# Reordering moved steps on four queues of a 32-head linear-attention kernel

## The chip, the cores and the metric

One core of a Trainium2 chip runs the whole program. The time is device microseconds of one execution; the kernel before took 1068.86 us in the median of three runs (1068.38 to 1069.27). Engines are written as in the profile: PE multiplies, DVE, ACT and POOL work element by element, and SP issues most transfers.

## The reference, cut to what matters

The input is 2 sequences of 512 tokens with 512 channels. It is layer-normalised to `xn`; the output is `x + attention(xn) + experts(xn)`.

```python
qkv = silu(xn @ qkv_w.T)                    # 32 heads of 128, q, k and v
for blk in blocks:                          # linear attention with decay, kv is the running state
    scores = (cq @ ck.T) * diag_decay
    out = scores @ cv + (cq * q_decay) @ kv
    kv = kv * block_decay + (ck * k_decay).T @ cv
attn = attn * rsqrt(mean(attn * attn, -1) + eps) * norm_w
y = (sigmoid(xn @ gate_w.T) * attn) @ out_w.T
# beside it: xn @ W_base.T + b_base + a mixture of 8 rank-16 experts, top 2 of them
```

Every product must be good to fp32: each operand is split in a high part (fp32r) and a low part (whole minus high), and a product is three matmuls (high by high, low by high, high by low).

## The kernel before, in words

**Tiling.** Heads are taken four at a time, in eight passes of `body(g)`: g = 0 is written out as the first, 1 to 6 are a hardware loop, 7 is the last ("final") and has its own order on every engine. A body has eight *steps* s = 0 to 7 (head s // 2, sequence s % 2) and eight *units* of projection (`V1, V2, QK1, QK2, G23, QK3, QK0, G01`: values, queries and keys, gates). Each unit is computed as seven products of half size (a Strassen-like scheme) into the PSUM banks p, q and r, and ACT and DVE put the parts together.

**One attention step**, in the order in which its data goes:

- PE `scores(s)` writes `score`; DVE `mask(s)` multiplies by a decay table; ACT `probs(s)` makes the high part `p_hi`, DVE `probs_lo(s)` the low one.
- ACT `keys(s)` scales the turned keys `keys_t`; PE `state(s)` multiplies them with the values into `side`; ACT `state_high(s)` and DVE `state_low(s)` split that into `state_hi` and `state_lo`; PE `inter(s)` multiplies the state with the queries, again into `side`.
- DVE `fade_cross(s)` multiplies that by the `fade` table which SP loaded; PE `attend(s)` writes `att`; DVE `add_cross(s)` adds the two; ACT `squares(s)` squares; POOL `add_square(s)` sums; DVE `gate_att(s)` gates; ACT `gated_hi(s)` and DVE `gated_lo(s)` split it for PE `output(t)`, whose 128x512 tiles DVE `add_out(t)` adds up in `acc`.

**Weights.** SP loads raw weights into two slots (`load_rows`, `load_v`) once the unit that held the slot is split (`unit_taken(g, i)` waits for its low part). POOL `combine(i)` forms sums of them, ACT `weight(i, j)` makes the high part `w_hi` of piece j, POOL `low(i, j)` the low part `w_lo`; `out_weight(k)` and `out_low(k)` do the same for the output weights, `wo_hi` and `wo_lo`. DVE `lo(i, c)` makes the low part of what came out of bank c (`q_lo`, `k_lo`).

**The end.** In the final body PE runs `output(8)` (which needs `out_low(1)`), `inter(7)`, a product of `G01`, `rms(0, 0)`, `output(9)`, `attend(7)`, `output(10)`, a product, then `rms(1, 1)`, eight matmuls with one column each that need POOL's `add_square(7)`. POOL also adds the bias to the residual tiles `y` (`add_bias(b, u)`), which SP loads with `load_y`: tiles (1, 0) of that list, those of `add_bias(0, 1)`, once `scores(7)` is done, the next pair once `inter(7)` is done.

**What sets the order.** Nothing is scheduled at build time: each engine runs its list top to bottom, as the lists of calls in `body` have it, and a semaphore wait stops everything behind it on that engine. PE's list is the same in both kernels. In it, `scores(2)` is followed by a product, `output(-1)` and `state(2)`; `state(5)` by a product, `output(6)`, `inter(5)`, `attend(5)`; `state(7)` by a product, `output(8)`, `inter(7)`.

Of the kernel before, what the change touches and what calls it, by code (L numbers as in the profile page):

```python
# [31 lines left out]
V1, V2, QK1, QK2, G23, QK3, QK0, G01 = range(UNITS)  # L32
# [63 lines left out]
def build(nc, x, w_chunks, norm_w, a_router, b_base, slopes, out):  # L96
# [7 lines left out]
    with ctx:  # L104
# [176 lines left out]
        def _(sp):  # L281
            def load_rows(slot, first, second):

                for r, q in enumerate((first, second)):
                    sp.dma_start(raw[slot][:, 2 * r:2 * r + 2, :], w_chunks[bass.ds(q, 1)].rearrange("a p (c n) -> (a p) c n", c=2)).then_inc(raw_in[slot], 16)
# [15 lines left out]
            def load_fade(head):  # L301

                at_least(sp, cross_made, 2 * head)
                sp.dma_start(fade[:], near_dram[bass.ds(head, 1), 0:1].rearrange("a p n -> (a p) n").to_broadcast([P, HALF])).then_inc(fade_in, 16)
# [20 lines left out]
            def unit_taken(g, i):  # L325

                sp.wait_ge(wlo[3], unit(g, i) + 1)
# [23 lines left out]
            def body(g, first=False, final=False):  # L351
# [8 lines left out]
                load_rows(0, 20 * g + 8, 20 * g + 9)  # L360
                unit_taken(g, QK2)
                load_rows(1, 20 * g + 13, 20 * g + 17)
                load_fade(4 * g + 1)
# [71 lines left out]
        def _(pool):  # L435
# [44 lines left out]
            def body(g, first=False, final=False):  # L480
# [12 lines left out]
                def out_low(k):  # L493
                    pool.wait_ge(wohi, 2 * g + k + 1)
                    pool.tensor_tensor(wo_lo[:, :, :].rearrange("p a n -> p (a n)"), raw[0][:, :, :].rearrange("p a n -> p (a n)"),
                                       wo_hi[:, :, :].rearrange("p a n -> p (a n)").bitcast(F32), ALU.subtract).then_inc(wolo, 1)
# [23 lines left out]
                def add_square(s):  # L520
                    if first and s < 0:
                        return
                    N = STEPS * g + s
                    pool.wait_ge(squared, N + 1)
                    at_least(pool, summed, N)
                    pool.tensor_tensor(sum_sq[:, s % 2, :], sum_sq[:, s % 2, :], square[:], ALU.add).then_inc(summed, 1)  # L526

                if final:
# [40 lines left out]
                    add_square(5)  # L569
                    out_low(1)  # L570
                    add_square(6)
                    add_bias(0, 1)
# [92 lines left out]
        def _(act):  # L665
# [101 lines left out]
            def body(g, first=False, final=False):  # L767
# [91 lines left out]
                if final:  # L859
# [59 lines left out]
                    keys(2)  # L919
                    weight(G23, 1)  # L920
                    probs(2)
                    weight(G23, 3)
# [55 lines left out]
                    state_high(5)  # L978
# [5 lines left out]
                    silu(QK3, "r")  # L984
                    whole(QK3, "r")
# [12 lines left out]
                    squares(6)  # L998
                    keys(7)
                    gated_hi(6)  # L1000
                    probs(7)
                    state_high(7)
                    copy_m1(G01)
                    copy_u2(G01)
                    squares(7)
# [66 lines left out]
                keys(2)  # L1072
                weight(G23, 1)
                probs(2)
                weight(G23, 3)
# [53 lines left out]
                state_high(5)  # L1129
# [5 lines left out]
                silu(QK3, "r")  # L1135
                whole(QK3, "r")
# [16 lines left out]
                silu(QK0, "q")  # L1153
                keys(7)
                gated_hi(6)
                hi(QK0, "q")
                probs(7)
                state_high(7)
# [4 lines left out]
                silu(QK0, "r")  # L1163
                weight(NEXT + V1, 2)
# [4 lines left out]
                weight(NEXT + V2, 1)  # L1169
                copy_u2(G01)  # L1170
                squares(7)
# [128 lines left out]
        def _(dve):  # L1300
# [52 lines left out]
            def body(g, first=False, final=False):  # L1353
# [206 lines left out]
                if final:  # L1560
# [88 lines left out]
                    state_low(5)  # L1649
                    gated_lo(4)  # L1650
                    lo(QK3, "x")
                    lo(QK3, "q")
                    add_out(6)
                    fade_cross(5)
                    lo(QK3, "r")
# [140 lines left out]
                state_low(5)  # L1796
                gated_lo(4)
                lo(QK3, "x")
                lo(QK3, "q")
                add_out(6)  # L1800
                fade_cross(5)
                lo(QK3, "r")
# [19 lines left out]
                state_low(7)  # L1822
                add_out(8)
                lo(QK0, "x")
                fade_cross(7)
# [603 lines left out]
```

## Time and profile before

| | |
|---|---|
| median of three runs | 1068.86 us |
| profiled execution, its own time | 1069.27 us |
| its span (first to last instruction) | 1067.5 us |
| PE busy | 1057.5 us, 99% |
| ACT, DVE, POOL busy | 678.7, 644.8, 633.1 us (64, 60, 59%) |
| idle time of PE with a named releaser | 3.2, 2.4, 0.3, 0.2 and 0.2 us |
| mean granted TensorE clock | 0.997 |

The profiled execution is one of the three timed ones, and 1.8 us of its time lie outside the span. A body of the loop lasts some 125.5 us. Matmuls are pipelined: a 128x512 matmul is shown as some 0.39 us long while the next one starts 0.23 us after it, so PE counts as busy through waits shorter than the overlap, and the start times tell more than the busy share.

### The profile page before, as it was taken

How to read it: one execution, taken by the hardware profiler on the slowest of the kernel's cores; microseconds unless marked ns; L12 is line 12 of the kernel's file. 1: busy time of each engine (PE TensorE's matmuls, PEld its weight loads, DVE VectorE, ACT ScalarE, POOL GpSimd, SP SyncE). 2: the span in 40 equal slices, each digit the busy share in tenths (PEclk: the TensorE clock that was granted, in tenths of full speed). 3: DMA queues.
4: the chain of work that ended last, by engine and by line, in shares of the span. 5: the costliest groups of instructions: out<-in, count | busy, mean ns of one | idle time of the engine just before them, and what ended most of it. 6: DMA issues, size and time to landing. Idle time of an engine off the chain costs nothing.

```text
span 1067.5 us, 20381 instructions
## 1 busy us (share of the span) xinstructions
PE 1057.5 (99%) x6290; PEld 937.9 (88%) x6290; DVE 644.8 (60%) x1196; ACT 678.7 (64%) x1465; POOL 633.1 (59%) x626
## 2 busy tenths in 40 slices
PE   8999999999999999999999999999999999999997
PEld 7998889888898889988899888988889888998897
DVE  6866564656546575565746656465655647456566
ACT  9677565766567575675757656576666757567631
POOL 5558573674737646475645846376474755548554
PEclk9999999999999999999999999999999999999998
DMA  8223222131213222122211312223130322123232
GB/s 302 84 56 92 57 65 60 54 86 45 62 54 97 68 62 59 44 79 59 64 55 54 89 39 61 59 68 91 38 89 14 105 59 64 56 59 89 65 105 80
DMA packets 124579, 77.10 MB, mean 72 GB/s; under 512 B 82784, under 2 KB 104544, under 8 KB 124512
## 3 DMA queue, kind: packets, MB, share of 16 engines
q1 hardware_dynamic: 124224, 75.84, 24.9%
q8 instruction: 22, 0.36, 0.1%
q10 hardware_dynamic: 288, 0.52, 0.1%
q14 instruction: 45, 0.37, 0.1%
HBM read 63.23 MB, written 13.11 MB: 72 GB/s over the span
## 4 chain that ended last, share of the span: by engine, by line
PE 95%; DVE 1%; POOL 1%; DMA 1%; issue 1%; ACT 1%; SPq 0%; DVEq 0%; ACTq 0%; POOLq 0%
PE bank_q L1932 8%; PE bank_q L1933 8%; PE bank_q L1934 8%; PE bank_r L1932 6%; PE bank_p L1933 6%; PE bank_p L1934 6%; PE bank_p L1932 6%; PE bank_r L1933 6%; PE bank_r L1934 6%; PE outp L1932 5%; PE outp L1933 5%; PE outp L1934 5%; PE att L2037 4%; PE side L2018 3%; PE score L1992 3%; PE att L2043 3%
## 5 line engine op out<-in xcount | busy, mean ns | idle before, releaser
L475 POOL TENSOR_TENSOR w_lo<-combo,w_hi 128x768 fp32r<-128x768 f32 (+1 forms) x128 | 165.0, 1297 | 121.6 <-ACT w_hi L671 121.5
L475 POOL TENSOR_TENSOR w_lo<-raw,w_hi 128x256 fp32r<-128x256 f32 (+1 forms) x128 | 131.3, 1029 | 84.7 <-ACT w_hi L671 83.5
L526 POOL TENSOR_TENSOR sum_sq<-sum_sq,square 128x512 f32<-128x512 f32 x64 | 82.8, 1293 | 100.2 <-ACT square L849 100.2
L1500 DVE TENSOR_TENSOR acc<-acc,outp 128x512 f32<-128x512 f32 x116 | 79.1, 682 | 63.9 <-PE outp L1934 63.9
L1932 PE MATMUL bank_q<-c_hi,w_hi 128*128 128x512 f32 x276 | 108.5, 393 | 0.0
L1933 PE MATMUL bank_q<-c_lo,w_hi 128*128 128x512 f32 x276 | 107.9, 391 | 0.0
L1934 PE MATMUL bank_q<-c_hi,w_lo 128*128 128x512 f32 x276 | 107.8, 391 | 0.0
L1932 PE MATMUL outp<-wo_hi,g_hi 128*128 128x512 f32 x250 | 98.3, 393 | 0.2
L1933 PE MATMUL outp<-wo_lo,g_hi 128*128 128x512 f32 x250 | 97.9, 392 | 0.0
L1934 PE MATMUL outp<-wo_hi,g_lo 128*128 128x512 f32 x250 | 97.5, 390 | 0.0
L671 ACT ACTIVATE w_hi<-combo 128x768 fp32r<-128x768 f32 (+1 forms) x128 | 81.0, 634 | 21.1 <-issue 11.2
L465 POOL TENSOR_TENSOR combo<-raw 128x256 f32<-128x256 f32 x64 | 47.6, 744 | 74.7 <-DMA raw<-w_chunks 71.8
L1330 DVE TENSOR_TENSOR xs<-bank_r,xs 128x512 f32<-128x512 f32 x64 | 44.1, 690 | 77.5 <-ACT xs L671 56.1
L849 ACT ACTIVATE square<-att 128x512 f32<-128x512 f32 x64 | 38.3, 598 | 70.2 <-DVE att L1427 70.2
L671 ACT ACTIVATE xs<-bank_q 128x512 f32<-128x512 f32 x64 | 38.1, 596 | 56.4 <-PE bank_q L1934 56.4
L1932 PE MATMUL bank_p<-b_hi,w_hi 128*128 128x512 f32 x184 | 73.7, 400 | 0.0
L671 ACT ACTIVATE p_hi<-score 128x512 fp32r<-128x512 f32 x64 | 38.4, 601 | 54.3 <-DVE score L1401 33.4
L1933 PE MATMUL bank_p<-b_lo,w_hi 128*128 128x512 f32 x184 | 71.9, 391 | 0.0
L1934 PE MATMUL bank_p<-b_hi,w_lo 128*128 128x512 f32 x184 | 71.9, 391 | 0.0
L671 ACT ACTIVATE w_hi<-raw 128x256 fp32r<-128x256 f32 (+1 forms) x128 | 66.2, 524 | 8.7 <-PE bank_p L1934 6.9
L1324 DVE TENSOR_TENSOR bank_q<-bank_q,xs 128x512 f32<-128x512 f32 x64 | 44.4, 694 | 40.5 <-ACT xs L671 23.3
L1336 DVE TENSOR_TENSOR bank_r<-bank_r,ys 128x512 f32<-128x512 f32 x64 | 44.1, 688 | 39.3 <-PE bank_r L1934 39.3
(321 smaller groups left out, 3467.7 us busy)
## 6 DMA issues: line engine op xcount, KB each, us to landing
raw<-w_chunks SPq DMA_DIRECT2D x165, 256.0 KB, 3.3
keys_dram<-cross SPq DMA_DIRECT2D x192, 32.0 KB, 1.6
keys_t<-keys_dram SPq DMA_DIRECT2D x96, 64.0 KB, 2.4
near_dram<-near SPq DMA_DIRECT2D x2, 2048.0 KB, 9.7
table<-near_dram SPq DMA_DIRECT2D x32, 128.0 KB, 2.0
fade<-near_dram SPq DMA_DIRECT2D x32, 128.0 KB, 2.9
y<-x SPq DMA_DIRECT2D x8, 256.0 KB, 2.9
out<-acc SPq DMA_DIRECT2D x7, 256.0 KB, 2.1
```

The lines of the kernel that those rows point to most:

```text
L465: pool.tensor_tensor(combo[:, 0, :], r[:, 2, :], r[:, 3, :], ALU.add).then_inc(combos, 1)
L475: pool.tensor_tensor(piece(w_lo[i % 2], j), piece_source(i, j), piece(w_hi[i % 2], j).bitcast(F32), ALU.subtract).then_inc(wlo[j], 1)
L526: pool.tensor_tensor(sum_sq[:, s % 2, :], sum_sq[:, s % 2, :], square[:], ALU.add).then_inc(summed, 1)
L671: return act.activation(out_, in_, ACT.Copy, **kw)
L1324: dve.tensor_tensor(bq, bq, xs[:], ALU.add).then_inc(u2_made, 1)
L1330: dve.tensor_tensor(xs[:], br, xs[:], ALU.add).then_inc(c22_made, 1)
L1336: dve.tensor_tensor(br, br, ys[:], ALU.add).then_inc(c12_made, 1)
L1500: dve.tensor_tensor(tile, tile, outp, ALU.add).then_inc(acc_done, 1)
L1932: pe.matmul(out_, a_hi, b_hi, start=start, stop=False, skip_group_check=True)
L1933: pe.matmul(out_, a_hi, b_lo, start=False, stop=False, skip_group_check=True)
L1934: return pe.matmul(out_, a_lo, b_hi, start=False, stop=stop, skip_group_check=True)
L2037: return pe.matmul(att[:, a * HALF:a * HALF + HALF], v[r, b][:, a, e], p[:, a, :], start=a == 0 and v is v_hi and p is p_hi, stop=last, sk ...
```

## The change

Nothing is added or removed, and no wait or operand is different. Ten calls stand at another place in the lists of ACT, DVE, POOL and SP.

- SP, every body: `load_fade(4g+1)`, which waits for `fade_cross(1)`, now stands ahead of the wait for unit `QK2` and of the two loads into slot 1 (the raw weights of `G23`).
- ACT, every body: `keys(2)` after `weight(G23, 1)` and `probs(2)`; `state_high(5)` six calls later, after `silu(QK3, "r")`; `gated_hi(6)` ahead of `keys(7)`; `squares(7)` one call earlier.
- ACT, all but the final body: `state_high(7)` five calls later, after `silu(QK0, "r")`.
- DVE, every body: `state_low(5)` after the low parts of `gated_lo(4)`, `lo(QK3, "x")` and `lo(QK3, "q")`; `lo(QK3, "r")` ahead of `fade_cross(5)`.
- DVE, all but the final body: `state_low(7)` after `add_out(8)` and `lo(QK0, "x")`.
- POOL, final body: `add_bias(0, 1)` ahead of `out_low(1)`, `add_square(6)`.

```diff
 # SP, body
                 load_rows(0, 20 * g + 8, 20 * g + 9)
+                load_fade(4 * g + 1)
                 unit_taken(g, QK2)
                 load_rows(1, 20 * g + 13, 20 * g + 17)
-                load_fade(4 * g + 1)
                 move_keys(g, 3)
 # POOL, final body
                     add_square(5)
+                    add_bias(0, 1)
                     out_low(1)
                     add_square(6)
-                    add_bias(0, 1)
                     add_bias(0, 0)
 # ACT, bodies (the final one alike, apart from what is named above)
                 weight(QK2, 4)
-                keys(2)
                 weight(G23, 1)
                 probs(2)
+                keys(2)
                 weight(G23, 3)
...
                 squares(4)
-                state_high(5)
                 silu(QK3, "x")
                 hi(QK3, "x")
                 gated_hi(4)
                 silu(QK3, "q")
                 hi(QK3, "q")
                 silu(QK3, "r")
+                state_high(5)
                 whole(QK3, "r")
...
                 silu(QK0, "q")
+                gated_hi(6)
                 keys(7)
-                gated_hi(6)
                 hi(QK0, "q")
                 probs(7)
-                state_high(7)
                 silu(QK0, "x")
                 weight(NEXT + V1, 1)
                 hi(QK0, "x")
                 weight(NEXT + V1, 3)
                 silu(QK0, "r")
+                state_high(7)
                 weight(NEXT + V1, 2)
...
                 hi(QK0, "r")
                 weight(NEXT + V2, 1)
+                squares(7)
                 copy_u2(G01)
-                squares(7)
 # DVE, bodies
                 make_c12(QK3)
-                state_low(5)
                 gated_lo(4)
                 lo(QK3, "x")
                 lo(QK3, "q")
+                state_low(5)
                 add_out(6)
+                lo(QK3, "r")
                 fade_cross(5)
-                lo(QK3, "r")
...
                 make_c12(QK0)
-                state_low(7)
                 add_out(8)
                 lo(QK0, "x")
+                state_low(7)
                 fade_cross(7)
```

ACT's list in the loop body before, around step 5. `square` is `squares(4)`, `state_hi` is `state_high(5)`, the two `k_all` are the silus of banks x and q, `g_hi` is `gated_hi(4)`, `bank_r` is the silu of bank r:

```order
L849 ACTIVATE square<-att 128x512
L671 ACTIVATE state_hi<-side 128x128
L718 ACTIVATE k_all<-xs 128x512
L671 ACTIVATE k_hi<-k_all 128x256
L671 ACTIVATE g_hi<-att,norm_now 128x512
L718 ACTIVATE k_all<-bank_q 128x512
L671 ACTIVATE k_hi<-k_all 128x256
L718 ACTIVATE bank_r<-bank_r 128x512
```

And ACT's list in the changed kernel, at the same place:

```order
L849 ACTIVATE square<-att 128x512
L718 ACTIVATE k_all<-xs 128x512
L671 ACTIVATE k_hi<-k_all 128x256
L671 ACTIVATE g_hi<-att,norm_now 128x512
L718 ACTIVATE k_all<-bank_q 128x512
L671 ACTIVATE k_hi<-k_all 128x256
L718 ACTIVATE bank_r<-bank_r 128x512
L671 ACTIVATE state_hi<-side 128x128
```

Six instructions that were behind the copy of the state now stand ahead of it.

DVE's list in the loop body, around step 7. `state_lo` is `state_low(7)`, `acc` is `add_out(8)`, the first `k_lo` after it is `lo(QK0, "x")`:

```order
 L1336 TENSOR_TENSOR bank_r<-bank_r,ys 128x512
-L1412 TENSOR_TENSOR state_lo<-side,state_hi 128x128
-L1493 REGISTER_ALU
-L1500 TENSOR_TENSOR acc<-acc,outp 128x512
-L1349 TENSOR_TENSOR k_lo<-k_all,k_hi 128x256
+L1493 REGISTER_ALU
+L1500 TENSOR_TENSOR acc<-acc,outp 128x512
+L1349 TENSOR_TENSOR k_lo<-k_all,k_hi 128x256
+L1412 TENSOR_TENSOR state_lo<-side,state_hi 128x128
 L1420 TENSOR_TENSOR cross<-side,fade 128x256
```

The low part of the state now stands behind the addition of an output tile and a low part of the keys.

POOL's list at the end of the final body. `y` is `add_bias`, `wo_lo` is `out_low(1)`, `sum_sq` is `add_square(5)` and then `add_square(6)`:

```order
 L526 TENSOR_TENSOR sum_sq<-sum_sq,square 128x512
-L495 TENSOR_TENSOR wo_lo<-raw,wo_hi 128x1024
-L526 TENSOR_TENSOR sum_sq<-sum_sq,square 128x512
-L507 TENSOR_TENSOR y<-y,base_b 128x512 x6
+L507 TENSOR_TENSOR y<-y,base_b 128x512 x2
+L495 TENSOR_TENSOR wo_lo<-raw,wo_hi 128x1024
+L526 TENSOR_TENSOR sum_sq<-sum_sq,square 128x512
+L507 TENSOR_TENSOR y<-y,base_b 128x512 x4
```

Two of the eight additions of the bias moved ahead of the low part of the output weights.

## Rows read from the trace of the kernel before

**Rows 1.** Page, part 1: busy time, share of the span, instructions.

```profile
PE 1057.5 (99%) x6290; PEld 937.9 (88%) x6290; DVE 644.8 (60%) x1196; ACT 678.7 (64%) x1465; POOL 633.1 (59%) x626
```

**Rows 2.** Waits of PE: who ended them; us in total, times, longest.

```profile
PE side L2105 <- POOL sum_sq L526: 3.2, 1, 3.2
```

**Rows 3.** Timeline of ACT, step 5: start us, us, engine, line, tiles [idle before].

```profile
254.78 0.28 ACT L671 ACTIVATE state_hi<-side 128x128 fp32r<-128x128 f32 x1
254.95 0.62 ACT L718 ACTIVATE k_all<-xs 128x512 f32<-128x512 f32 x1
...
257.45 0.58 ACT L718 ACTIVATE bank_r<-bank_r 128x512 f32<-128x512 f32 x1
```

**Rows 4.** Timeline of DVE, step 5.

```profile
256.64 0.28 DVE L1412 TENSOR_TENSOR state_lo<-side,state_hi 128x128 fp32r<-128x128 f32 x1
256.83 0.74 DVE L1446 SCALAR_TENSOR_TENSOR g_lo<-att,norm_now,g_hi 128x512 fp32r<-128x512 f32 x1
```

**Rows 5.** Timeline of PE, step 5.

```profile
257.35 0.28 PE L1932 MATMUL side<-q_hi,state_hi 128*128 128x256 f32 x1
...
257.83 0.48 PE L2037 MATMUL att<-p_hi,v_hi 128*128 128x256 f32 x2
```

**Rows 6.** Timeline of DVE, step 7.

```profile
271.44 0.70 DVE L1440 SCALAR_TENSOR_TENSOR att<-tanh_g,att 128x512 f32<-128x512 f32 x1 [0.66 <-ACT square L849]
...
276.56 0.69 DVE L1500 TENSOR_TENSOR acc<-acc,outp 128x512 f32<-128x512 f32 x1 [0.79 <-PE outp L1934]
277.17 1.55 DVE L1349 TENSOR_TENSOR k_lo<-k_all,k_hi 128x256 fp32r<-128x256 f32 x1
```

**Rows 7.** DVE busy with `k_lo` in seven stretches, one a body.

```profile
151.70:152.30 0.60, 0.48 (x1) 1.00 0.00 0
...
sum 7.70, DVE 6.88; mean DVE 0.98
```

**Rows 8.** Timeline of PE, step 7.

```profile
273.18 0.60 PE L2018 MATMUL side<-v,keys_t 128*128 128x128 f32 x4
...
276.36 0.28 PE L1932 MATMUL side<-q_hi,state_hi 128*128 128x256 f32 x1
```

**Rows 9.** Timeline of ACT, step 7.

```profile
271.79 0.69 ACT L671 ACTIVATE keys_t<-keys_t,k_fade_now 128x128 f32<-128x128 f32 x2
272.37 0.69 ACT L671 ACTIVATE g_hi<-att,norm_now 128x512 fp32r<-128x512 f32 x1
```

**Rows 10.** Timeline of SP around its loads for `G23`.

```profile
198.63 2.10 SPq L285 DMA_DIRECT2D raw<-w_chunks  x4
204.99 0.33 SPq L304 DMA_DIRECT2D fade<-near_dram  x1
```

**Rows 11.** Tile `raw`, 195 to 206 us: its four loads' landing times.

```profile
DMA to landing us min/median/max: 2.8/3.1/3.9
```

**Rows 12.** Timeline of ACT, step 2.

```profile
207.74 0.63 ACT L671 ACTIVATE keys_t<-side,k_fade_now 128x128 f32<-128x128 f32 x2
```

**Rows 13.** Timeline of PE, step 2.

```profile
210.39 0.60 PE L2018 MATMUL side<-v,keys_t 128*128 128x128 f32 x4
```

**Rows 14.** Timeline of POOL at the end.

```profile
1019.98 2.40 POOL L495 TENSOR_TENSOR wo_lo<-raw,wo_hi 128x1024 fp32r<-128x1024 f32 x1 [1.11 <-ACT wo_hi L671]
...
1033.21 7.96 POOL L507 TENSOR_TENSOR y<-y,base_b 128x512 f32<-128x512 f32 x6 [6.00 <-DMA y<-x]
...
1044.59 1.25 POOL L526 TENSOR_TENSOR sum_sq<-sum_sq,square 128x512 f32<-128x512 f32 x1
```

**Rows 15.** Timeline of SP at the end.

```profile
1027.79 6.58 SPq L323 DMA_DIRECT2D y<-x  x6
```

**Rows 16.** Timeline of PE at the end.

```profile
1031.63 0.40 PE L1932 MATMUL outp<-wo_hi,g_hi 128*128 128x512 f32 x1
```

**Rows 17.** Stretches at the end: us, busy by engine, granted clock, DMA share, GB/s.

```profile
1045.90:1047.60 1.70, 1.70 (x8) 1.70 (x9) 1.51 (x3) 0.00 (x0) 0.00 (x0) 0.50 0.00 0
1047.60:1051.50 3.90, 3.90 (x16) 3.71 (x17) 2.48 (x6) 0.00 (x0) 1.02 (x1) 0.51 0.35 134
```

More of the change, by code:

```diff
@@ L1071, in body @@
                 weight(QK2, 4)
-                keys(2)
                 weight(G23, 1)
                 probs(2)
+                keys(2)
                 weight(G23, 3)
@@ L1128, in body @@
                 squares(4)
-                state_high(5)
                 silu(QK3, "x")
@@ L1135, in body @@
                 silu(QK3, "r")
+                state_high(5)
                 whole(QK3, "r")
@@ L1153, in body @@
                 silu(QK0, "q")
+                gated_hi(6)
                 keys(7)
-                gated_hi(6)
                 hi(QK0, "q")
                 probs(7)
-                state_high(7)
                 silu(QK0, "x")
@@ L1169, in body @@
                 weight(NEXT + V2, 1)
+                squares(7)
                 copy_u2(G01)
-                squares(7)
                 copy_u3(G01)
@@ L1795, in body @@
                 make_c12(QK3)
-                state_low(5)
                 gated_lo(4)
@@ L1799, in body @@
                 lo(QK3, "q")
+                state_low(5)
                 add_out(6)
+                lo(QK3, "r")
                 fade_cross(5)
-                lo(QK3, "r")
                 add_cross(5)
```

## The prediction

> **What bounds the kernel now.** I read the page first: PE is busy 99% of the span, and no other engine is above 64% [rows 1]. So time goes only where PE is kept waiting, and what PE does is the same in both kernels. The waits of PE come next: the one wait of note in which a moved call has a part is 3.2 us near the end, for POOL's `sum_sq` [rows 2]. It has a follow-up that the stretches show: behind the wait PE ran eight one-column matmuls for 1.7 us, and the granted clock was 0.50 in that stretch and 0.51 in the 3.9 us after it, the lower of TensorE's two levels (1.2 and 2.4 GHz) [rows 17]. At most 3.2 us, and what the slow clock took, can be won there. Everything else that the change can do is to make PE wait where it doesn't now. So the work is to take each moved call, find in the timeline when PE wants its result, and when the result will be there. I count times in the loop body of 180 to 306 us and take the other bodies as alike.
>
> The sum is made against the profiled execution's own 1069.27 us (span 1067.5 and 1.8 outside), which is 0.4 above the median.
>
> **Step 5: `state_high(5)` and `state_low(5)`.** Before, ACT copied the state at 254.78 and its next instruction began 0.17 later; the silu of bank r began at 257.45 [rows 3]. With the copy taken out, all of them come 0.17 earlier, the silu at 257.28; such an instruction takes its place for 0.60, so the copy now starts at 257.88 and ends at 258.16 (it takes 0.28). DVE has then done its three earlier low parts (`g_lo` at 256.64, the two of the keys at 257.3 and 257.6 to 258.05), and makes `state_lo` from 258.19 to 258.47. PE follows a semaphore by some 0.05 (my estimate, from instructions that start 0.02 to 0.1 behind their releaser in these timelines), so `inter(5)` starts at 258.52 instead of 257.35 [rows 5]: 1.2 us. One gain is set against it: before, `attend(5)` waited for `g_lo`, which stood behind `state_lo` on DVE [rows 4], and started at 257.83, where three matmuls 0.12 apart behind 257.35 would have had it at 257.71. That 0.1 and the slow start behind it, 0.2 together, are gone. Net 1.0 a body, in eight bodies: **8.0 us**. Bounds 0.8 to 1.3 each, 6.4 to 10.4.
>
> **Step 7: `keys(7)`.** `gated_hi(6)` now stands ahead of it and waits for DVE's gating, which ends at 271.44 + 0.70 = 272.14 [rows 6]. It takes its place for 0.57, so the keys run at 272.74 instead of 271.79 [rows 9] and end 0.95 later, at 273.43 instead of 272.48. PE wanted them at 273.18 [rows 8]: `state(7)` at 273.48, 0.3 late.
>
> **Step 7: `state_low(7)`.** This is the costly one, because it closes a ring through PE. `state_lo` now stands behind `add_out(8)`, and that waits for PE's `output(8)`, the last thing that PE does before `inter(7)`, which waits for `state_lo`. So PE must stand still for as long as DVE takes. In the trace: `inter(7)` began at 276.36 [rows 8] while the last matmul of `output(8)` was still draining, and `add_out(8)` began at 276.56; `k_lo` began 0.61 later [rows 6]. `k_lo` took 0.98 in the mean of seven bodies, from 0.48 in the first [rows 7] to 1.55 in this one [rows 6]. Then `state_lo`, 0.28, and 0.05 to PE. From 276.56: 0.61 + 0.98 - 0.08 (the next instruction starts that much before the end of one) + 0.28 + 0.05 = 1.84, so `inter(7)` at 278.40, 2.0 us late. The copy on ACT, `state_high(7)`, is moved too, but ends near 276.7, inside that wait. Bounds by the shortest and the longest `k_lo`: 1.5 to 2.6.
> With the keys' 0.3: 2.3 a body, in seven bodies (the final one keeps its order here): **16.3 us**; bounds 7 x 1.5 = 10.5 (the keys hidden) and 7 x 3.0 = 21.
>
> Why `k_lo` takes 0.48 in one body and 1.55 in another is a rule of the Trainium skill, "SBUF — State Buffer", section "Who interferes with whom": a VectorE instruction with two SBUF inputs and a GpSimd one that reads SBUF take turns, whole instruction by whole instruction, and whoever starts second waits. `k_lo` has two SBUF inputs, and POOL makes `w_lo` there, so the trace agrees. By that rule the sum would rise with each `w_lo` that DVE meets at its start; the effect is already in the seven bodies' mean.
>
> **Step 2: the load of the fade.** SP now waits for `fade_cross(1)` before it loads the raw weights of `G23`. The fade went out at 204.99, while the four weight loads went out from 198.63 on, 0.53 apart, the last two of them those of `G23` [rows 10]. Now these two follow the fade, at 205.6 and 206.15. The four landed 2.8 to 3.9 after their issue, 3.1 in the median [rows 11]: 209.25, at worst 210.05. On ACT `weight(G23, 1)` waits for them, now ahead of the keys: it starts at 209.3, `probs(2)` 0.35 later, `keys(2)` 0.5 after that at 210.15, and with their 0.63 [rows 12] (at 207.74 before) they end at 210.8. PE wants them at 210.39 [rows 13]: 0.45 late. 8 x 0.45 = **3.6 us**. Bounds: 0 (the loads land by 208.8) to 8 x 1.3 = 10.4.
>
> **The end.** Before, POOL did `out_low(1)` at 1019.98 in 2.40 and only then waited for `y` [rows 14]. Now it waits first. SP issues those loads once `scores(7)` is done, from 1027.79 on [rows 15], and POOL's wait for them ended at 1033.21 [rows 14]. Two additions (7.96 / 6 = 1.33 each) and 2.40 for `wo_lo`: done at 1038.25. PE wants it at 1031.63 for `output(8)` [rows 16] and stands for 6.6 us. From there: the last pair of `y` is asked for behind `inter(7)`, 1.4 + 0.5 later at 1040.15 and 0.4 more, and lands 3.1 after that as the weights do [rows 11], near 1043.6; two additions to 1046.2, the power 1.0, two additions 2.5, the square 1.25: `add_square(7)` done at 1050.95 instead of 1045.84 [rows 14]. PE gets to `rms(1, 1)` by itself at 1045.9 - 3.2 + 6.6 = 1049.3 [rows 2, 17], and some 2 us later with the lower clock that a wait like this brings [rows 17]. Both ways it starts at about 1051, 5.1 later than before. Now the gain: with hardly a wait ahead of `rms(1, 1)` the 5.6 us at the lower clock behind it [rows 17] run at the higher, which saves 2 to 2.6. Net **+3 us**; bounds 0 (the wait is shorter) and 7 (both).
>
> **What costs nothing.** `lo(QK3, "r")` starts at the same time (its high part on ACT sets it); `fade_cross(5)` ends 1.3 later, in step with the later PE; `squares(7)` is then early and PE late.
>
> **Sum.** 8.0 + 16.3 + 3.6 + 3 = 30.9. 1069.3 + 30.9 = 1100.2; by the median, **1099.8 us**, 2.9% slower. All lower bounds: 6.4 + 10.5 + 0 + 0 = 17, 1086; all upper ones: 10.4 + 21 + 10.4 + 7 = 49, 1118.
>
> **Rivals.**
> 1. *The waits pay off.* The moves win the 3.2 us [rows 2], the 2.6 of slow clock, and 0.2 in eight bodies, 7.4 in all: 1061.5. For it: `squares(7)` comes sooner. Against it: it asks that POOL's `wo_lo` be done when PE reaches 1031.63 [rows 16], so that `y` lands by 1026.6, before it was even asked for at 1027.79 [rows 15]; and that DVE's `state_lo` not wait for `add_out(8)`, which its place in the list forbids. 3%.
> 2. *Nothing shows*, each late result meeting slack that I don't see: 1068.9. Against it: PE's start times at `inter(5)` and `inter(7)` have none [rows 5, 8]. 1%.
> 3. *The clock falls in every body.* After a wait at step 7 it goes to its lower level, as at the end [rows 17], at some 2 us a time in seven bodies: 30.9 + 14, 1114. The price is half of the 3.9 us at 0.51 [rows 17]. Against it: the wait there was 3.2 with 1.7 of near nothing behind; mine are 2. 7%.
> 4. *Short locks*: `k_lo` near 0.48 at its new place, the keys of steps 2 and 7 hidden: 17 + 3, 1089. Nothing sets POOL's phase, so 10%.
> 5. *Long locks*: DVE meets a `w_lo` each time, `k_lo` 1.6 or more, and the raw weights land at 3.9: 30.9 + 7 x 0.6 + 8 x 0.8 = 41.5, 1110. By the skill's rule this is how it goes wherever POOL is busy without a break. 12%.
> 6. *The sum as above*, 1093 to 1107: 67%.
>
> A change under 0.2% can't be told from none here. Faster 3%, same 1%, slower 96%. The range, with two cases in ten left out: 1088 to 1114 (on the upper side half of case 3, on the lower the first two and a part of 4).
>
> **What would show it.** In the profile after: PE's busy share down to some 96 or 97%; among PE's waits `side` for DVE `state_lo`, the largest, with `inter(7)` near 2 us seven times and `inter(5)` near 1.2 eight times; `side` for ACT `keys_t` at `state(2)`, small; `outp` for POOL `wo_lo` once, 6 to 7 us; none or little for `sum_sq`. ACT shows `w_hi` waiting for raw weights by DMA at step 2. I would be wrong if `state_low(7)` were followed at once by `inter(7)` with PE not waiting, or if the clock were at its lower level inside the bodies.

## The result, and the profile after

| | before | changed |
|---|---|---|
| median of three runs | 1068.86 us (1068.38 to 1069.27) | 1109.2 us (1107.92 to 1111.37) |
| profiled execution, its span | 1069.27, 1067.5 | 1107.44, 1105.6 |
| mean granted clock | 0.997 | 0.997 |

The ratio is 1.038, with a 95% interval of 1.0353 to 1.0408: 3.8% slower, where 2.9% was forecast. The time is inside the range of 1088 to 1114, and above the 1093 to 1107 to which the prediction gave 67%. The spread of the timed runs goes with the clock: the one of 1111.37 had 0.993 in the mean, the other two 0.997. Medians and ratios here leave out one execution, the profiled one of `x4_lo_only`, below, which took 1488.82 us at a granted clock of 0.655 in the mean, and no run shows why.

The page of the changed kernel, part 1, answers [rows 1]: the same 6290 matmuls, 7.0 us more of PE busy (part of which is matmuls shown longer behind a wait), and a share of 96%.

```profile
PE 1064.5 (96%) x6290; PEld 934.2 (85%) x6290; DVE 643.7 (58%) x1196; ACT 677.4 (61%) x1465; POOL 634.5 (57%) x626
```

The waits of PE in the changed kernel (who ended them: us in total, times, longest) answer [rows 2], where one wait of note stood:

```profile
PE side L1932 <- DVE state_lo L1412: 17.0, 15, 1.8
PE side L2018 <- ACT keys_t L671: 8.5, 15, 1.7
PE outp L1932 <- issue: 6.2, 1, 6.2
...
PE side L1999 <- DVE cross L1420: 1.6, 8, 0.2
PE bank_q L1932 <- ACT ys L671: 0.9, 1, 0.9
PE side L2105 <- POOL sum_sq L526: 0.6, 1, 0.6
```

Fifteen waits for `state_lo` are `inter(5)` in eight bodies and `inter(7)` in seven; `keys_t` is `state(2)` eight times and `state(7)` seven. The line with "issue" is `output(8)`: the view names no releaser, though the timeline further down shows POOL's `wo_lo` ending just ahead of it. And `cross` is a wait that no step of the prediction had.

These waits are smaller than what they cost, because a wait counts only from the end of the drawn-out last matmul. So I took the cost from start times: PE runs the same 6290 matmuls in the same order in both kernels, and where the distance between the start of one and of the next grew, time was lost. The growth, added up by place:

| place | forecast | measured |
|---|---|---|
| step 2, `state(2)` | 3.6 | 9.5 (1.9 in the first body, 1.0 to 1.2 in the others) |
| step 5, `inter(5)`, `attend(5)` | 8.0 | 6.9 (0.9 in seven bodies, 0.7 in the last) |
| step 6, turning the keys (`side<-ident,k_all`) | 0 | 3.4 (0.42 in each of eight: 0.37, and 0.05 of a slow start behind it) |
| step 7, `state(7)` | 2.1 | 3.0 (0.42 in each of seven) |
| step 7, `inter(7)` | 14.2 | 12.0 (1.6 to 2.1 in each of seven) |
| `output(10)`, two bodies | 0 | -0.7 |
| the end | 3 | 4.0 (+6.3 at `output(8)`, +1.7 of low clock behind it, +1.1 for `ys`; -2.6 of the wait for `sum_sq`, -2.5 of low clock behind that) |
| everywhere else | 0 | -0.1 |
| sum | 30.9 | 38.0, of a span that is 38.1 longer |

**Step 2**, changed kernel, timeline of SP, ACT and PE (start us, us, engine, line, tiles, [idle before and releaser]); it answers [rows 10, 12, 13]:

```profile
210.34 0.33 SPq L304 DMA_DIRECT2D fade<-near_dram  x1
210.93 0.86 SPq L285 DMA_DIRECT2D raw<-w_chunks  x2
...
215.21 0.42 ACT L671 ACTIVATE w_hi<-raw 128x256 fp32r<-128x256 f32 x1 [2.01 <-DMA raw<-w_chunks]
...
216.01 0.62 ACT L671 ACTIVATE keys_t<-side,k_fade_now 128x128 f32<-128x128 f32 x2
...
216.68 0.71 PE L2018 MATMUL side<-v,keys_t 128*128 128x128 f32 x4 [0.78 <-ACT keys_t L671]
```

The two raw loads now follow the fade. ACT stands 2.01 us for them, with the mask's product and the keys queued behind, and PE takes up `state(2)` 0.05 after the keys' end at 216.63.

**Steps 5 and 6**, changed kernel, timeline of PE, ACT and DVE; it answers [rows 3 to 5]:

```profile
264.78 0.39 PE L1932 MATMUL side<-q_hi,state_hi 128*128 128x256 f32 x1 [0.84 <-DVE state_lo L1412]
...
267.20 0.44 PE L1999 MATMUL side<-ident,k_all 128*128 128x128 f32 x2 [0.20 <-DVE cross L1420]
...
265.49 0.60 ACT L671 ACTIVATE q_hi<-bank_r 128x512 fp32r<-128x512 f32 x1 [0.34 <-PE side L1934]
...
264.43 0.29 DVE L1412 TENSOR_TENSOR state_lo<-side,state_hi 128x128 fp32r<-128x128 f32 x1
...
266.12 0.69 DVE L1349 TENSOR_TENSOR q_lo<-bank_r,q_hi 128x512 fp32r<-128x512 f32 x1 [0.81 <-ACT q_hi L671]
266.73 0.41 DVE L1420 TENSOR_TENSOR cross<-side,fade 128x256 f32<-128x256 f32 x1
```

`inter(5)` was over by 265.5, but `fade_cross(5)` (`cross`) begins at 266.73: DVE first waits for ACT's `q_hi` and makes `q_lo`. And ACT's `q_hi` had itself waited for the last matmul of `inter(5)` (`side L1934`), because `inter(5)` reads the `q_hi` that it overwrites. So this too is a chain from PE's own product back to PE: `inter(5)`, ACT's high part, DVE's low part, `fade_cross(5)`, the turning of the keys.

**Step 7**, changed kernel, timeline of PE and DVE; it answers [rows 6, 8]:

```profile
284.35 0.39 PE L1934 MATMUL outp<-wo_hi,g_lo 128*128 128x512 f32 x1
286.10 0.38 PE L1932 MATMUL side<-q_hi,state_hi 128*128 128x256 f32 x1 [1.36 <-DVE state_lo L1412]
...
284.77 0.69 DVE L1500 TENSOR_TENSOR acc<-acc,outp 128x512 f32<-128x512 f32 x1 [1.37 <-PE outp L1934]
285.38 0.47 DVE L1349 TENSOR_TENSOR k_lo<-k_all,k_hi 128x256 fp32r<-128x256 f32 x1
285.76 0.28 DVE L1412 TENSOR_TENSOR state_lo<-side,state_hi 128x128 fp32r<-128x128 f32 x1
```

This is the ring, read in five rows: PE's last matmul of `output(8)`, then DVE's addition of it, a low part, the low part of the state, and PE again 0.06 after that ends. DVE busy with that `k_lo`, in the seven bodies (stretch, busy; the last column before the sum is GB/s), answers [rows 7]:

```profile
155.28:155.97 0.69, 0.63 (x1) 1.00 0.00 0
...
675.08:676.06 0.98, 0.92 (x1) 1.00 0.02 8
...
sum 4.32, DVE 3.90; mean DVE 0.56
```

**The end**, changed kernel, timeline of POOL and PE, which answers [rows 14, 16]:

```profile
1067.10 2.48 POOL L507 TENSOR_TENSOR y<-y,base_b 128x512 f32<-128x512 f32 x2 [14.68 <-DMA y<-x]
1069.54 2.34 POOL L495 TENSOR_TENSOR wo_lo<-raw,wo_hi 128x1024 fp32r<-128x1024 f32 x1
...
1071.98 0.77 PE L1932 MATMUL outp<-wo_hi,g_hi 128*128 128x512 f32 x1 [6.18 <-issue]
```

And stretches of it (us, busy by engine, granted clock, DMA share, GB/s), which answer [rows 17]:

```profile
1064.00:1071.90 7.90, 1.80 (x16) 1.59 (x14) 1.47 (x4) 0.28 (x1) 4.80 (x4) 0.79 0.26 86
1071.90:1079.00 7.10, 7.02 (x38) 6.39 (x39) 2.78 (x5) 0.00 (x0) 3.82 (x4) 0.75 0.23 74
...
1087.00:1092.00 5.00, 5.00 (x38) 4.74 (x38) 3.38 (x9) 1.51 (x3) 2.17 (x2) 1.00 0.27 105
```

`wo_lo` ends at 1071.88 and PE starts at 1071.98. The clock fell in and behind this wait, and no longer behind `rms(1, 1)`: the last stretch has 1.00 where before it was 0.51.

### The profile page after: what moved, and what is told of

It is laid out like the page before. It is cut to its first block, busy times and chain, and to the rows that moved or that the text cites. A ratio compares the mean times of both kernels' runs of the same rounds, so it can differ in the third digit from the quotient of the medians.

```text
span 1105.6 us, 20381 instructions
## 1 busy us (share of the span) xinstructions
PE 1064.5 (96%) x6290; PEld 934.2 (85%) x6290; DVE 643.7 (58%) x1196; ACT 677.4 (61%) x1465; POOL 634.5 (57%) x626
## 4 chain that ended last, share of the span: by engine, by line
PE 84%; DVE 7%; issue 3%; ACT 3%; DMA 1%; POOL 1%; DVEq 0%; SPq 0%; ACTq 0%; POOLq 0%
PE bank_q L1932 7%; PE bank_q L1934 7%; PE bank_q L1933 7%; PE bank_p L1934 5%; PE bank_p L1933 5%; PE bank_p L1932 5%; PE outp L1932 5%; PE bank_r L1932 5%; PE outp L1933 5%; PE outp L1934 5%; PE bank_r L1933 5%; PE bank_r L1934 5%; PE att L2037 3%; PE side L2018 3%; PE score L1992 2%
## 5 line engine op out<-in xcount | busy, mean ns | idle before, releaser
L1934 PE MATMUL bank_q<-c_hi,w_lo 128*128 128x512 f32 x276 | 107.8, 391 | 0.0
L1934 PE MATMUL outp<-wo_hi,g_lo 128*128 128x512 f32 x250 | 97.9, 392 | 0.0
L671 ACT ACTIVATE w_hi<-raw 128x256 fp32r<-128x256 f32 (+1 forms) x128 | 66.1, 524 | 24.0 <-DMA raw<-w_chunks 17.2
L671 ACT ACTIVATE xs<-bank_q 128x512 f32<-128x512 f32 x64 | 38.1, 596 | 56.8 <-PE bank_q L1934 56.8
L1934 PE MATMUL bank_p<-b_hi,w_lo 128*128 128x512 f32 x184 | 72.0, 391 | 0.0
```

What stands on the lines that cost most here:

```text
L671: return act.activation(out_, in_, ACT.Copy, **kw)
L1934: return pe.matmul(out_, a_lo, b_hi, start=False, stop=stop, skip_group_check=True)
```

## The experiments

Each part was undone in the changed kernel (`x1`, `x2`, `x3`, `x7`, `x10`, and three at once in `x12`), or done alone in the kernel before (`x4`, `x5`, `x11`); `x6` moves one call to show the ring; `x8` and `x9` try to win the wait at the end. All ratios are to the kernel before on the same chip. A difference "less" or "more" is one of medians; the kernels ran on several chips, on which the kernel before had 1068.86 to 1069.49, and the interval of the changed kernel's ratio alone is 3 us to either side. So a difference of 3 or 4 us is hardly clear of the noise by the times, and its evidence is where the trace shows it.

### x1: the fade's load behind the raw weights again

```diff
-                load_fade(4 * g + 1)
                 unit_taken(g, QK2)
                 load_rows(1, 20 * g + 13, 20 * g + 17)
+                load_fade(4 * g + 1)
```

> The changed kernel with one part undone: SP again loads the fade behind the two loads of G23; the order on ACT (keys(2) last) stays. Theory (head of line on SP): state(2) waits 1.0 to 1.9 us in each body of the changed kernel, 9.5 in all, and that goes but for some 0.1 a body that the ACT order costs by itself, as keys(2) then end at about the moment PE wants them; 8 to 9.5 us faster than the changed kernel, about 1100. Rival (the order on ACT is the cost, the load is not): nearly all of it stays, 1107 to 1109.

Measured 1100.72 us (1099.64 to 1105.75), ratio 1.0314 (1.0288 to 1.034): 8.5 less than the changed kernel. Waits of PE in it:

```profile
PE side L1932 <- DVE state_lo L1412: 17.2, 15, 1.8
...
PE side L2018 <- ACT keys_t L671: 2.0, 9, 0.5
```

The waits for `keys_t` fell from 8.5 to 2.0, and those for `state_lo` stayed (17.0 and 17.2). `state(2)` is late in the first body alone, by 0.8 us; `keys(2)` behind `weight(G23, 1)` and `probs(2)` costs nothing in the other seven once the weights are there. So 8.7 of the 9.5 us are the place of one transfer in SP's list.

### x2: state_high(7) and state_low(7) back

```diff
                 make_c12(QK0)
+                state_low(7)
                 add_out(8)
                 lo(QK0, "x")
-                state_low(7)
```

(and `state_high(7)` ahead of `silu(QK0, "x")` on ACT)

> The changed kernel with state_high(7) and state_low(7) back at their places in the seven bodies that moved them. Theory (a ring through PE: state_low(7) behind add_out(8) behind output(8)): the jump of 1.6 to 2.1 us at inter(7) goes in seven bodies, 12.1 us, less 0.3 in two bodies where PE waited for add_out(9) before; 1097. Rival (a late engine: ACT or DVE are behind at that point anyway, since keys(7) are later): part of the wait stays as one for state_lo or att, 1102 or more.

Measured 1097.63 us (1096.49 to 1098.98), ratio 1.0266 (1.0249 to 1.0283): 11.6 less. Waits of PE in it:

```profile
PE side L2018 <- ACT keys_t L671: 9.0, 15, 1.8
...
PE side L1932 <- DVE state_lo L1412: 6.7, 8, 0.9
```

Seven waits for `state_lo` are gone, eight (`inter(5)`) are left, and no other wait in the bodies took their place. The two profiled executions differ by 8.5 us only: 12.1 are won at `inter(7)`, but the clock fell to 0.50 in the first body (87.8 to 91.2 us), which cost 1.6, and the wait at `output(8)` was 7.5 instead of 6.2. POOL cannot begin what PE waits for there before the last load of a pair of `y` has landed, 3.8 us after its issue in the changed kernel and 5.1 here; in the six traces with the changed end the wait was 5.9 to 7.5.

### x6: state_low(7) between add_out(8) and the low part of the keys

```diff
                 add_out(8)
+                state_low(7)
                 lo(QK0, "x")
-                state_low(7)
```

> The changed kernel with state_low(7) right behind add_out(8), so that lo(QK0, x) stands behind it. Theory (the ring through PE is the cost, the low part of the keys and its wait for POOL only the smaller part): inter(7) still waits, 1.2 us instead of 1.6 to 2.1; 7 x 0.4 + 0.6 for the two bodies where it was longer = 3.3 us faster than the changed kernel, about 1105. Rival (the low part of the keys is what costs, as the seven durations of the kernel before, up to 1.6 us, suggest): 7 us or more faster.

Measured 1105.52 us (1104.8 to 1105.92), ratio 1.0341 (1.0324 to 1.0358): 3.7 less. Waits of PE in it:

```profile
PE side L1932 <- DVE state_lo L1412: 13.9, 15, 1.1
```

`inter(7)` is now 1.14 us late in each of the seven bodies, where it was 1.52 to 1.98 (without the 0.1 right behind it): 3.3 us in all. With `x2` this splits the cost: 1.14 is the ring with `add_out(8)` in it, and the rest is the `k_lo`, 0.38 of it at its shortest, which is `k_lo` less its overlap.

### x3: add_bias(0, 1) behind out_low(1) again

```diff
                     add_square(5)
-                    add_bias(0, 1)
                     out_low(1)
                     add_square(6)
+                    add_bias(0, 1)
```

> The changed kernel with add_bias(0, 1) behind out_low(1) and add_square(6) again; squares(7) stays ahead of copy_u2(G01). Theory: the 6.3 us wait at output(8) goes, the end is then as before or better: a wait of some 2.4 us for ys, one of 1 us for sum_sq, the same sum as before, 4 us faster than the changed kernel, and up to 2.6 more if the clock does not fall there; 1102.5 to 1105. Rival (the wait at output(8) was paid by slack that came back at rms, so that undoing it gives little): 1107 to 1109.

Measured 1104.05 us (1101.83 to 1105.93), ratio 1.0335 (1.0318 to 1.0353): 5.2 less. Waits of PE in it:

```profile
PE bank_q L1932 <- ACT ys L671: 2.5, 1, 2.5
```

The 6.2 us wait at `output(8)` is gone. With it gone, another of the changed end shows: 2.5 us for `ys`, which is `copy_u2(G01)` on ACT, behind `squares(7)` now. In the profiled execution the clock never fell (its mean is 1.000), and that is the fastest of the four.

### x5: state_high(5) and state_low(5) alone, in the kernel before

```diff
 # ACT
-                state_high(5)
                 silu(QK3, "x")
...
                 silu(QK3, "r")
+                state_high(5)
 # DVE
-                state_low(5)
                 gated_lo(4)
                 lo(QK3, "x")
                 lo(QK3, "q")
+                state_low(5)
```

> The kernel before with state_high(5) and state_low(5) moved alone, fade_cross(5) ahead of lo(QK3, r) as before. Theory: inter(5) waits 1.0 and starts slow by 0.1, 0.2 comes back at attend(5): 0.9 a body, 7.1 in all, 1076, and no wait at the transposes of scores(6), as fade_cross(5) can run once inter(5) is done. Rival (the whole 1.2 to 1.3 a body of step 5 in the changed kernel comes from this move, lo(QK3, r) has no part in it): 1079.

Measured 1076.01 us (1075.25 to 1076.82), ratio 1.0069 (1.0052 to 1.0085): 7.0 more than before. Waits of PE in it:

```profile
PE side L1932 <- DVE state_lo L1412: 6.8, 8, 0.9
```

Each body loses 1.0 + 0.11 at `inter(5)` and gets 0.22 back at `attend(5)`. There is no wait at the turning of the keys, and the rival's 1079 did not come: that wait is the work of the other call.

### x4 and x11: lo(QK3, "r") ahead of fade_cross(5), alone, in the kernel before

```diff
                 add_out(6)
-                fade_cross(5)
                 lo(QK3, "r")
+                fade_cross(5)
```

> The kernel before with one move alone: lo(QK3, r) ahead of fade_cross(5), which I had put at nothing. Theory: lo(QK3, r) starts at 259.45 in the second body and fade_cross(5) behind it ends at 260.47, while PE wants to overwrite side with the transposes of scores(6) at 259.51, so PE waits 1.0 us in each of eight bodies: 1076 to 1077. Rival (it costs what it does in the changed kernel, 0.37 a body): 1072. Rival of the prediction (nothing): 1069.

Measured 1077.84 us, ratio 1.0075 (1.0057 to 1.0093), 8.9 more than before, where 7 to 8 was expected; neither rival came. Its trace is that of the one execution left out above and tells nothing of this wait, hence `x11`, the same kernel:

> The same kernel as x4_lo_only, for a trace of it: the kernel before with lo(QK3, r) ahead of fade_cross(5), alone. x4 timed 1077.8. My theory: each of eight bodies shows PE waiting about 1.0 to 1.1 us for fade_cross(5) at the transposes of step 6, because hi(QK3, r) on ACT comes that much after inter(5): 1077.8. Rival: the 8.9 us of x4 are the clock's: then the trace has less than 0.5 a body at that place and stretches at the lower clock.

Measured 1078.15 us (1077.14 to 1078.85), ratio 1.0083 (1.0068 to 1.0099). Waits of PE, and DVE's timeline in step 5:

```profile
PE side L1999 <- DVE cross L1420: 6.9, 8, 0.9
```

```profile
260.77 0.69 DVE L1349 TENSOR_TENSOR q_lo<-bank_r,q_hi 128x512 fp32r<-128x512 f32 x1 [0.61 <-ACT q_hi L671]
261.38 0.41 DVE L1420 TENSOR_TENSOR cross<-side,fade 128x256 f32<-128x256 f32 x1
```

Now the same place of the kernel before, whose rows the prediction did not use:

```profile
258.76 0.41 DVE L1420 TENSOR_TENSOR cross<-side,fade 128x256 f32<-128x256 f32 x1
259.45 0.69 DVE L1349 TENSOR_TENSOR q_lo<-bank_r,q_hi 128x512 fp32r<-128x512 f32 x1 [0.28 <-ACT q_hi L671]
```

```profile
259.51 0.38 PE L1999 MATMUL side<-ident,k_all 128*128 128x128 f32 x2
```

The cost could have been read there. `fade_cross(5)` ran first, ended at 259.17, and PE used its tile 0.34 later. Put behind `q_lo`, it starts 0.61 after 259.45, at 260.06, and ends at 260.47: PE at 260.53 instead of 259.51, 1.02 late. The trace shows 1.02 to 1.03 in all eight bodies, 8.2 us, and a fall of the clock only at the end, as before; so it is not the clock.

### x10: lo(QK3, "r") back, in the changed kernel

The same two lines, the other way round, in the changed kernel.

> The changed kernel with lo(QK3, r) behind fade_cross(5) again. The trace of the changed kernel shows the transposes of the scores of step 6 starting 0.37 us later than they would, once a body, which my prediction had at nothing. My theory: the low part stands in front of fade_cross(5) there and waits for ACT's high part, and without it that 0.37 goes in eight bodies: 1109.2 - 2.9 = 1106.3. Rival: the transposes wait for fade_cross(5) because its own input inter(5) is late, and the low part ahead of it fits in that gap: no change, 1109.

Measured 1105.59 us (1104.95 to 1106.71), ratio 1.0338 (1.0324 to 1.0352): 3.6 less, where 2.9 was expected, and no wait for `cross` is left: in the trace PE is 0.42 us earlier there in each of eight bodies, 3.4 in all. So the rival is out. The same two lines are worth 9 us in the kernel before and 3 to 4 here: in the changed kernel PE is itself late from `inter(5)` on, by 1.0, and DVE's detour is mostly beside that.

### x12: three parts back at once

The edits of `x1`, `x2` and `x3` together.

> The changed kernel with three parts put back at once: the fade's load on SP, state_high(7) and state_low(7), and add_bias(0, 1). What is left is step 5, keys(2) and keys(7) behind other work, gated_hi(6) and squares(7). My theory by the trace of the changed kernel: before 1068.9 + 7.1 (inter(5)) + 2.9 (transposes of step 6) + 0.8 (state(2) of the first body) + 2.1 (state(7)) = 1081.8, and the three parts taken from 1109.2 by what each alone gave back (8.5 + 11.6 + 5.2) say 1083.9: between 1080.5 and 1084.5. Rival: the waits hid each other, and with PE early again lo(QK3, r) costs its full 1.1 a body as in x4: 1086 or more.

Measured 1082.53 us (1079.47 to 1084.02), ratio 1.0114 (1.0098 to 1.013). Waits of PE in it:

```profile
PE side L1932 <- DVE state_lo L1412: 6.8, 8, 0.9
```

It lies between the two sums (1081.8 and 1083.9), so the three costs add up, as far as medians of four executions can say. The rival failed: the turning of the keys is 0.37 late in each body (0.42 with the slow start), as in the changed kernel. What keeps `lo(QK3, "r")` cheap is the late `inter(5)`, and step 5 was left as it was.

### x7: keys(7) ahead of gated_hi(6) again

```diff
                 silu(QK0, "q")
-                gated_hi(6)
                 keys(7)
+                gated_hi(6)
```

> The changed kernel with keys(7) ahead of gated_hi(6) again. Theory: the jump of 0.32 and 0.11 us at state(7) goes in seven bodies, 3.0 us, 1106. Rival (hidden: what comes back at state(7) is lost at inter(7), which waits for DVE): no change, 1109; but as inter(7) waits for output(8), which PE itself would run sooner, I hold this for unlikely.

Measured 1110.54 us (1108.82 to 1111.24), ratio 1.0384 (1.0367 to 1.0402): no gain, so my theory missed, and the rival that I held for unlikely was right. The 3.0 us at `state(7)` are won, and lost again at `inter(7)`. DVE busy with the `k_lo` of the ring, and the waits of PE, both of `x7`:

```profile
155.11:155.59 0.48, 0.42 (x1) 1.00 0.00 0
284.48:285.71 1.23, 1.17 (x1) 1.00 0.02 7
...
sum 7.08, DVE 6.67; mean DVE 0.95
```

```profile
PE side L1932 <- DVE state_lo L1412: 19.7, 15, 2.3
```

The mean `k_lo` is 0.95 instead of 0.56, and that is 2.8 us in seven bodies. DVE now reaches it earlier against POOL's `w_lo`. Timeline of the second body in `x7`:

```profile
284.13 1.27 POOL L475 TENSOR_TENSOR w_lo<-raw,w_hi 128x512 fp32r<-128x512 f32 x1
...
284.51 1.17 DVE L1349 TENSOR_TENSOR k_lo<-k_all,k_hi 128x256 fp32r<-128x256 f32 x1
...
285.94 0.58 PE L1932 MATMUL side<-q_hi,state_hi 128*128 128x256 f32 x1 [2.07 <-DVE state_lo L1412]
```

`k_lo` starts 0.38 into a `w_lo` that lasts till 285.40, and ends 0.28 after it. In the changed kernel it started at 285.38 while the `w_lo` at hand ended at 285.56, and took 0.47; the shortest of all its 62 took 0.41. The Trainium skill ("SBUF — State Buffer", "Who interferes with whom") has DVE and GpSimd take turns by whole instructions on the ports they share; here the trace agrees, with 0.41 for the shortest and 1.17 for one that began 0.38 into a `w_lo`. It is no matter of this body: in each of the seven bodies of `x7`, of the changed kernel and of the kernel before, the `k_lo` at this place began while POOL made a `w_lo` and ended 0.28 us after that `w_lo`. So its end is set by POOL, and when DVE comes to it 0.43 sooner, it ends no sooner: that is why the 3.0 us are lost again.

The trace of `x7` shows something else too. Its stretch right behind that wait:

```profile
286.00:290.00 4.00, 4.00 (x12) 3.33 (x13) 0.89 (x2) 1.27 (x3) 4.00 (x5) 0.58 0.23 29
```

The granted clock was 0.58 there: it fell behind `inter(7)`, and a second time in a later body, at 548.8 us. Each fall cost 1.6 us by the start times. In the changed kernel's trace it did not fall in a body. So 3.0 won at `state(7)`, 2.8 lost to `k_lo` and 3.2 to the clock: the profiled execution of `x7` is 3.6 us longer than that of the changed kernel, with 0.8 more of it at the end. All four executions of `x7` had a mean clock of 0.992 to 0.994; whether putting the keys back brings the falls, or they came by chance, is not shown.

### x8 and x9: the wait for the last sum of squares, in the kernel before

The wait of 3.2 us for `sum_sq` [rows 2] and the low clock behind it [rows 17] are the one thing that could be won. `x8` brings `add_square(7)` forward:

```diff
 # DVE, final body
+                    add_cross(7)
                     add_experts(1)
-                    add_cross(7)
                     gate_att(7)
 # POOL, final body
                     add_bias(1, 1)
+                    add_square(7)
                     power(4, slice(0, 4))
                     add_bias(1, 0)
-                    add_square(7)
```

> The kernel before with another end: in the final body DVE runs add_cross(7) ahead of add_experts(1), and POOL add_square(7) ahead of power(4) and add_bias(1, 0). Theory: att is whole at 1039.8, its square at 1040.5, and POOL adds it behind add_bias(1, 1) at 1041.1 to 1042.4, when PE wants it at 1042.6: the wait of 3.2 us goes, and with it the slow clock behind it, 2.6 us: 1063. Rival (what is moved back on POOL and DVE is late next: the roots and the parts of the result ahead of the last tiles): 1066 to 1069.

Measured 1067.39 us (1066.5 to 1068.74), ratio 0.9986 (0.9976 to 0.9996): 0.1% faster, where 1063 was expected and the rival had 1066 to 1069. Waits of PE, and the stretch behind the new one:

```profile
PE outp L1932 <- DVE acc L1500: 2.6, 1, 2.6
```

```profile
1047.00:1051.40 4.40, 4.34 (x17) 3.65 (x18) 2.36 (x7) 1.99 (x4) 2.64 (x2) 0.61 0.31 119
```

The wait for `sum_sq` is gone, and 2.6 us of another stand at `output(11)`, for DVE's `add_out(10)`; the clock falls behind that one instead (0.61). `x9` adds:

```diff
 # DVE, final body
                     gate_att(7)
+                    add_out(10)
                     inverse_root(0, 0)
                     result(0)
-                    add_out(10)
```

> The kernel before with the two edits of x8_square_sooner and a third in the final body: DVE add_out(10) ahead of inverse_root(0, 0) and result(0). In x8 PE waited 2.6 us for that addition at output(11) (1044.47 to 1047.06), and ran 3.4 us at the lower clock behind it. DVE can do it at 1041.9, right behind gate_att(7), since output(10) was multiplied by 1040.5. My theory: the last wait of PE in this stretch and the slow clock behind it are gone, 2.6 + 1.2 less than x8's 1067.4: 1063.6, 0.5% faster than before, in a range of 1062.8 to 1065. Rival: the chain to the last outputs (add_square(7), the powers of POOL, inverse_root(1, 1), gated_hi(7)) ends at the same time in any case, so that PE only waits later, for g_hi or for a bank: 1066.5 to 1067.5, as x8.

Measured 1066.36 us (1065.1 to 1067.6), ratio 0.997 (0.9959 to 0.998). Timeline of PE:

```profile
1048.96 0.38 PE L1932 MATMUL bank_r<-bt_hi,hw_hi 128*128 128x256 f32 x1 [2.53 <-DVE xs L1330]
```

And of DVE ahead of it:

```profile
1043.42 1.25 DVE L1311 TENSOR_TENSOR rs<-rs 128x4 f32<-128x4 f32 x1 [0.28 <-POOL rs L454]
1044.70 1.21 DVE L1312 SCALAR_TENSOR_TENSOR rs<-rs 128x4 f32<-128x4 f32 x1
...
1048.22 0.68 DVE L1330 TENSOR_TENSOR xs<-bank_r,xs 128x512 f32<-128x512 f32 x1
```

The rival was right again (1063.6 was expected). `output(11)` runs at 1044.88 without a wait, and then PE stands 2.5 us for `xs`, the next thing that DVE makes, behind three results and the inverse root, whose first two instructions of four columns took 1.25 and 1.21 (the same ones 5.4 and 4.3 us later took 0.15 and 0.16). The clock fell behind this wait too (0.50 from 1050.2 to 1053.6). It is 0.3% faster than the kernel before, and faster than the changed kernel by some 43 us. Three moved calls pushed one wait along PE's list and took little off it. That DVE's list of the final body is what is late there, whoever waits for it, is my reading of the two traces; a shorter list was not tried.

## Why the prediction was right, and where its steps missed

The forecast slowdown was 30.9 us, the measured one 40.3, and the central case ended at 1107: the range held because it was 26 us wide. Of the 9.4 us between them, 7.1 are in the traces (38.0 for 30.9) and the rest is how the timed executions differ from the profiled ones. The terms missed both ways, by +5.9, +3.4, +0.9, +1.0 and by -2.2, -1.1 and -0.7, so that a part of the errors cancelled by luck.

- **The sign and the mechanism.** PE had no slack at the moved calls, so each late result became a wait. `x1`, `x2`, `x3`, `x5` and `x12` show it part by part.
- **Step 5** held: 6.9 for 8.0, and the mechanism in each detail, the 0.22 given back at `attend(5)` included.
- **Step 7, the ring** held with 12.0 for 14.2. The term that was too big is `k_lo`: I took the mean of before, 0.98 [rows 7], and at its new place it took 0.56. `x7` shows why a mean from another place in the body is no price: 0.56 or 0.95 by the phase of POOL. What prices it is the end of POOL's `w_lo` plus 0.28.
- **Step 7, the keys**: 0.42 each for 0.3. But `x7` shows that this term and the one above aren't independent: 2.8 of the 3.0 us came back in `k_lo`.
- **Step 2** is the term that was mis-sized: 9.5 for 3.6, the largest error. The queue was right (fade first, the raw weights behind it, ACT behind them). The landing was not: in this body, issued at 210.93 and 211.46, they landed 3.4 and 3.7 us later, where I took the median of before, 3.1 [rows 11], for both. ACT waits for the later one, so the worst landing of before, 3.9, was the row to take: with it the prediction's own chain gives 0.45 + 0.8 = 1.25 a body, where 1.0 to 1.2 were measured in seven bodies and 1.9 in the first. It is no matter of one body: the second load behind the fade landed 3.7 to 4.1 us after its issue in all eight. The trace of before has such pairs too, behind the load of another fade (issued at 231.06 and 231.62, landed 3.3 and 3.7 later). The sum is inside the bounds, near their upper end; and the sign "`keys_t`, small" did not come, with 8.5 us in the waits.
- **`lo(QK3, "r")`**, put at nothing, is the step that was wrong: 3.4 here (`x10`), 8 to 9 alone (`x4`, `x11`). The prediction let `fade_cross(5)` end 1.3 later "in step with the later PE", and never asked who wants it next. The 0.34 of slack ahead of PE's next use of `side` stood in the trace. Nor does the low part start at the same time as before: its high part on ACT waits for `inter(5)`, which is late.
- **The end**: 4.0 for 3, nearly as worked out: 6.3 for 6.6 at `output(8)`, and 2.5 of low clock saved for 2 to 2.6. But `rms(1, 1)` starts 6.5 later, not 5.1. `add_square(7)` ends 1.5 later than worked out, because the low clock behind `output(8)` also delayed `inter(7)` and with it the request for the last pair of `y`, which went out at 1075.55. And 1.1 for `ys` (a wait of 0.9) was not foreseen: `squares(7)` was put at nothing, and is ahead of `copy_u2(G01)` on ACT.
- **The rivals.** The nearest by number is the fifth, 1110, and half of its mechanism came: the late landing. The other half, long locks, did not; `k_lo` was short in six of seven bodies. That the time came near its 1110 is chance: `lo(QK3, "r")`, the keys and the clock of the timed executions stand in the place of the locks. The third (the clock falls in every body) did not come: the profiled execution has no fall in a body, and two of the three timed ones have its mean clock of 0.997. The third of them, with 0.993, must have had more of the low clock; where is not shown. `x7` had two such falls and `x2` one, so it was no idle thought, but it is a matter of single bodies.

## What to carry to other kernels

When a call is put behind another on an in-order queue, ask two things of each instruction that it passes or is passed by: what is its own wait, and who wants its result next and with how much slack. The costliest pattern is a ring: an engine's result for PE queued behind something that needs PE's own last product. And where one wait at a tail is bought away by reordering, look first at which engine's work is late there; with that engine's work as long as before, the wait moves on to the next result.

## What the runs showed of the hardware that I had not expected

- The same low part of 128x256 took 0.41 to 1.36 us in `x7` (up to 1.58 in the kernel before). At the place behind `add_out(8)` it ended 0.28 after the `w_lo` that POOL was making, in 21 bodies of 21, however long it had stood, and a 0.4 us shift of PE's schedule (`x7`) changed its mean from 0.56 to 0.95. A local gain can be returned at once in this way.
- The clock fell behind waits of about 2 us inside bodies: 2.07 and 1.83 at `inter(7)` in `x7` (0.58 in the stretch shown), 1.81 at `state(2)` in the first body of `x2`. After waits of 1.67 and 1.82 in the changed kernel, and after four more of 1.82 to 2.26 in `x7`, it did not. What decides that stays open.
